# Starting each softmax sum from two tiles instead of from a copy of the first

## The diff under test

Step `j == 0` of a block no longer adds anything. Step `j == 1` adds the tiles of steps 0 and 1 into `acc`; in block 0, where step 1 leaves out the first 128 columns, these are copied from the first tile by a multiplication with ones. The counts that others wait for follow from `added`. `POOL_BLOCKS` is empty, so `on_pool(s_, 0)` is false everywhere and head 0 stays on VectorE. The memset of a column of `carry`, which nothing reads, goes.

```diff
--- before.py
+++ after.py
@@ -37,6 +37,7 @@
 MAX_ROW = P - 1
 S_RING, MX_RING, P_RING = 3, 2, 10
 WST = 4
+POOL_BLOCKS = ()
 
 
 def at_least(eng, sem, value):
@@ -168,7 +169,6 @@
         mxp = sb("mxp", [P, 2, NB, 2 * TPB, NB], F32, att)
         nmf = sb("nmf", [P, 2, TPB, 2], F32, att)
         nm = sb("nm", [P, D // (2 * TPB), 2, TPB], F16, att)
-        carry = sb("carry", [P, NMAX], F32, att)
         mrow = sb("mrow", [2 * 2 * TPB, P], F16, att)
         ones = sb("ones", [P, D], F32, att)
         att.close()
@@ -261,6 +261,7 @@
         ld_v = [sem(f"ld_v_{c}") for c in range(NB)]
         s_done, exp_done, pv_done = sem("s_done"), sem("exp_done"), sem("pv_done")
         sums = [sem("sums_a"), sem("sums_b")]
+        sums_pool_a = sem("sums_pool_a")
         mx_done, mx_read = sem("mx_done"), sem("mx_read")
         nm_ready, mrow_in = sem("nm_ready"), sem("mrow_in")
         misc_done, misc_read = sem("misc_done"), sem("misc_read")
@@ -387,24 +388,46 @@
 
         block = ctx.enter_context(nc.Block())
 
+        def on_pool(s_, hd):
+            return hd == 1 or STEPS[s_][0] in POOL_BLOCKS
+
+        def adds_at(s_):
+
+            b, j = STEPS[s_]
+            return 0 if j == 0 else 2 if (b, j) == (0, 1) else 1
+
+        def added(iv, k, hd):
+
+            par, s_ = divmod(k, NSTEP)
+            if STEPS[s_][1] == 0:
+                s_ += 1
+            same = [(x, adds_at(x)) for x in range(NSTEP) if on_pool(x, hd) == on_pool(s_, hd)]
+            s = sums[1] if hd == 1 else sums_pool_a if on_pool(s_, hd) else sums[0]
+            return s, (2 * iv + par) * sum(n for _, n in same) + sum(n for x, n in same if x <= s_)
+
         def add_up(e, eng, iv, k, hd):
 
             par, s_ = divmod(k, NSTEP)
             b, j = STEPS[s_]
+            if j == 0:
+                return
             c0 = P * max(j - TPB * b, 0)
             done = iv * PER_BODY + k
             src = PB[:, (2 * k + hd) % P_RING, c0:]
             dst = acc[:, b % 2, hd, c0:]
             e.wait_ge(exp_done, done * 2 + hd + 1)
-            if j == 0:
-
+            if j == 1:
+
+                first = PB[:, (2 * k - 2 + hd) % P_RING, :]
+                s = added(iv, k, hd)[0]
                 if not (iv == 0 and par == 0 and b < 2):
                     e.wait_ge(misc_done, sums_done(iv, par, b - 2) if b >= 2 else sums_done(iv, par - 1, b + 2))
-
-                eng.tensor_tensor(dst, src, ones[:, 0:1].broadcast_to([P, BLK]), ALU.mult).then_inc(sums[hd], 1)
+                if c0:
+                    eng.tensor_tensor(acc[:, b % 2, hd, 0:c0], first[:, 0:c0], ones[:, 0:1].broadcast_to([P, c0]), ALU.mult).then_inc(s, 1)
+                eng.tensor_tensor(dst, first[:, c0:], src, ALU.add).then_inc(s, 1)
             else:
-                e.wait_ge(sums[hd], done)
-                eng.tensor_tensor(dst, dst, src, ALU.add).then_inc(sums[hd], 1)
+                e.wait_ge(*added(iv, k - 1, hd))
+                eng.tensor_tensor(dst, dst, src, ALU.add).then_inc(added(iv, k, hd)[0], 1)
 
         NCONST = 3 + 2 + H + NB
 
@@ -640,6 +663,8 @@
             e.wait_ge(o_done, 2)
             def steps(iv, first, end):
                 for k in range(first, end):
+                    if on_pool(k % NSTEP, 0):
+                        add_up(e, g, iv, k, 0)
                     add_up(e, g, iv, k, 1)
 
             bodies(steps)
@@ -797,7 +822,7 @@
                         unit = 2 * k + hd
                         e.wait_ge(s_done, iv * (2 * PER_BODY) + unit + 1)
                         at_least(e, pv_done, iv * PER_BODY + ((unit - P_RING) // 2 + 1))
-                        at_least(e, sums[hd], iv * PER_BODY + ((unit - P_RING) // 2 + 1))
+                        at_least(e, *added(iv, k - P_RING // 2, hd))
                         a.activation(PB[:, unit % P_RING, c0:], s_bank(unit)[:, c0:], ACT.Exp,
                                      bias=bts[:, par, hd, s_:s_ + 1], scale=0.125).then_inc(exp_done, 1)
                     for i, kind, upar, what in misc_at(iv, k):
@@ -1031,7 +1056,7 @@
                     transpose_rows().then_inc(misc_done, 1)
                 else:
                     for hd in range(2):
-                        e.wait_ge(sums[hd], iv * PER_BODY + (NSTEP * upar + BLOCK_END[what]))
+                        e.wait_ge(*added(iv, NSTEP * upar + BLOCK_END[what] - 1, hd))
                         last = pe.matmul(bank(MISC)[D * hd:D * (hd + 1), :], ones[:, :], acc[:, what % 2, hd, :], start=True, stop=True)
                     last.then_inc(misc_done, 1)
 
@@ -1364,8 +1389,6 @@
             def max_read(m, r, count):
                 b, qt, hd, c, n = max_shape(m)
                 e.wait_ge(mx_done, count)
-                if c == b:
-                    v.memset(carry[:, m:m + 1], 0.0)
                 to, src = mxp[:, r, b, 2 * qt + hd, c:c + 1], mx_bank(m)[:, 0:n]
                 if c == b:
 
@@ -1410,7 +1433,7 @@
                         rows = [i for i, use in enumerate(MISC_USES) if use[1] == "row" and use[0] <= k]
                         e.wait_ge(misc_done, iv * NMISC + (rows[-1] + 2 if rows else 1))
                         negate(r, blocks, iv * (2 * NMAX) + reads, iv * 8 + (dv0 + 2 + 4 * par + {4: 1, 20: 2, 32: 4}[s_]))
-                    if not (iv == 0 and k == 0):
+                    if not (iv == 0 and k == 0) and not on_pool((k - 1) % NSTEP, 0):
                         add_up(e, v, iv, k - 1, 0)
                     if k > 0:
                         for i, kind, upar, what in misc_at(iv, k - 1):
```

## The computation

```python
q, k, v = (x @ Wq), (x @ Wk), (x @ Wv)          # 2048 tokens, 16 heads of 64
q, k = _rmsnorm(q, q_rms_w), _rmsnorm(k, k_rms_w)
bias = -dist * omega_eff * gate                  # per head and key
scores = einsum('bihd,bjhd->bhij', q, k) * scale + where(causal, bias, -inf)
attn = softmax(scores)                           # exp(s - max) / sum over the keys j
y = einsum('bhij,bjhd->bihd', attn, v) @ Wproj
```

## Baseline

| what | value |
|---|---|
| time, median of three | 1099.87 us |
| the profiled execution's own time, and its span | 1100.02 us, 1098.2 us |
| TensorE (PE) busy | 988.7 us, 90% |
| VectorE (DVE) busy | 956.8 us, 87% |
| ScalarE (ACT) busy | 661.2 us, 60% |
| GpSimd (POOL) busy | 582.5 us, 53% |
| from 500 to 700 us, within the attention | PE 197.39 of 200, DVE 191.49, ACT 130.43, POOL 110.67 |
| TensorE's granted clock from 500 to 700 us | 1.00 of full speed |

### Profiler output for the unedited kernel

One profiled execution on the slowest core, in us unless ns is written; L12 is line 12 of the kernel. 1 busy time (PEld: TensorE's weight loads), 2 busy tenths in 40 slices (PEclk: granted clock), 3 DMA queues, 4 the chain that ended last, 5 costly groups with the idle time before them and its releaser, 6 DMA issues.

```text
span 1098.2 us, 22226 instructions
## 1 busy us (share of the span) xinstructions
PE 988.7 (90%) x7704; PEld 583.1 (53%) x7704; DVE 956.8 (87%) x2053; ACT 661.2 (60%) x1122; POOL 582.5 (53%) x480
## 2 busy tenths in 40 slices
PE   1789999954699999999999999999999999898996
PEld 0567777741244545545544544544544545697664
DVE  3788899884699999999999999999999997586798
ACT  2266666640166566666666666666666667556884
POOL 3789898640146556556556456455455457401354
PEclk9889999975599999999999999999999999999997
DMA  4225444349021321321321321321311200000002
GB/s 147 72 69 159 149 146 124 115 154 223 7 59 30 93 55 32 96 49 36 92 51 39 87 52 40 91 47 39 98 41 40 73 2 2 23 1 1 1 0 77
DMA packets 91576, 74.51 MB, mean 68 GB/s; under 512 B 9266, under 2 KB 86840, under 8 KB 91480
## 3 DMA queue, kind: packets, MB, share of 16 engines
q1 hardware_dynamic: 89944, 71.16, 22.7%
q0 software_dynamic: 1536, 2.11, 0.8%
HBM read 46.64 MB, written 27.61 MB: 68 GB/s over the span
## 4 chain that ended last, share of the span: by engine, by line
PE 51%; DVE 24%; issue 12%; DMA 4%; ACT 4%; POOL 3%; SPq 1%; DVEq 1%; ACTq 0%; POOLq 0%
PE PS L1023 13%; PE PS L1005 8%; DVE acc L407 7%; DVE mxp L1375 6%; PE PS L1056 6%; PE PS L1061 6%; PE PS L1106 4%; PE PS L924 4%; PE PS L1134 3%; DMA qT_d<-STQ 2%; DVE acc L404 2%; PE PS L1035 2%; DMA E<-L_tok_special_table_dram,spec_ids 2%; PE PS L1145 1%; DVE OT L1395 1%
## 5 line engine op out<-in xcount | busy, mean ns | idle before, releaser
L801 ACT ACTIVATE PB<-PS,bts 128x512 f32<-128x512 f32 (+3 forms) x640 | 383.5, 622 | 185.4 <-PE PS L1061 169.4
L407 POOL TENSOR_TENSOR acc<-acc,PB 128x512 f32<-128x512 f32 (+3 forms) x288 | 325.9, 1131 | 217.1 <-ACT PB L801 210.8
L1023 PE MATMUL PS<-PB,V 128*64 128x512 f32 (+3 forms) x1280 | 288.1, 528 | 0.0
L1375 DVE TENSOR_REDUCE mxp<-PS 128x1 f32<-128x512 f32 x384 | 255.6, 681 | 30.0 <-PE PS L1005 29.8
L1005 PE MATMUL PS<-A,BM 128*64 128x512 f16 (+3 forms) x1280 | 235.1, 365 | 29.2 <-DMA BM<-qT_d 11.2
L407 DVE TENSOR_TENSOR acc<-acc,PB 128x512 f32<-128x512 f32 (+3 forms) x288 | 244.5, 849 | 6.1 <-ACT PB L801 5.7
L1056 PE MATMUL PS<-B,A 128*64 128x512 f16 (+3 forms) x1280 | 228.9, 349 | 4.6 <-DMA B<-mrow 4.2
L1061 PE MATMUL PS<-B,A 128*64 128x512 f16 (+3 forms) x1280 | 228.7, 349 | 0.0
L1005 PEld LDWEIGHTS PS<-A,BM 128*64 128x64 f16 x1280 | 74.3, 110 | 108.1 <-DVE mxp L1375 47.5
L1372 DVE CUSTOM_DVE_ANT_0 PS<-PS,mask_m 128x128 f32<-128x128 f32 (+3 forms) x256 | 124.2, 494 | 8.3 <-issue 8.2
L1056 PEld LDWEIGHTS PS<-B,A 128*64 128x64 f16 x1280 | 77.7, 110 | 94.4 <-issue 58.3
(11 more groups left out here) (200 smaller groups left out, 1436.4 us busy)
## 6 DMA issues: line engine op xcount, KB each, us to landing
v_d<-VS SPq DMA_DIRECT2D x16, 512.0 KB, 2.6
qT_d<-STQ SPq DMA_DIRECT2D x8, 1024.0 KB, 6.0
kT_d<-STK SPq DMA_DIRECT2D x8, 1024.0 KB, 6.2
B<-qT_d SPq DMA_DIRECT2D x32, 256.0 KB, 4.5
A<-kT_d SPq DMA_DIRECT2D x32, 256.0 KB, 2.9
V<-v_d SPq DMA_DIRECT2D x32, 256.0 KB, 3.3
A<-kT_d SPq DMA_DIRECT2D x8, 512.0 KB
BM<-qT_d SPq DMA_DIRECT2D x32, 128.0 KB, 5.4
```

Of the source, the lines that this page charges most:

```text
L407: eng.tensor_tensor(dst, dst, src, ALU.add).then_inc(sums[hd], 1)
L801: a.activation(PB[:, unit % P_RING, c0:], s_bank(unit)[:, c0:], ACT.Exp, bias=bts[:, par, hd, s_:s_ + 1], scale=0.125).then_inc(exp_done, 1)
L1023: last = pe.matmul(o_bank(b)[rows, c0:], V[:, j, rows], PB[:, (2 * k + hd) % P_RING, c0:], start=j == 0, stop=j == block_tiles(b) - 1)
L1375: v.tensor_reduce(to, src, AX.X, ALU.max).then_inc(mx_read, 1)
```

## Timing with the edit

Faster: a run takes 1.1% less time than it did.

The changed kernel takes 1087.31 us, median of six runs from 1085.77 to 1088.98, beside 1099.85 us for six runs of the kernel before: a ratio of 0.9886, 95% interval 0.9873 to 0.9899, so 12.5 us less.

The account below looks back on a forecast made before the run. VectorE and TensorE bound the attention in turn; TensorE needs 78.3 of each head pair's 81.98 us, leaving 3.7. Two thirds of that, about 2.4 us a pair, 19 us over eight pairs, gave 1081 us, between 1073 and 1092.

Parts of the forecast that it names:

- the fillings: Attention, VectorE: 32 single-column memsets per head pair counted at 0.059 us each, 1.9 us removed.
- VectorE and TensorE take turns as the bound: Attention: wide steps chain through TensorE, 2.15 us a step; at diagonal steps VectorE falls behind and takes over the chain.
- VectorE is relieved by 6.1 us per pair: Attention, VectorE: copies less a kept 128-column fill, 4.3 us, plus single-column memsets, 1.9 us, removed per head pair.
- TensorE's slack of 3.7: Attention: head pair of 81.98 us against TensorE's counted 78.3; at most 3.7 us a pair, 30 us in all, recoverable.
- The copies less the fill: Attention, VectorE: four copies of 1.20 us per pair removed, a 128-column fill of at most 0.54 kept; 4.3 us.
- GpSimd's copies are off the chain: Attention: GpSimd loses its first-tile copies too, which was claimed to be off the chain; no gain was sized.
- two thirds of a slack of 3.7 us per pair would close: Attention: of the most a faster VectorE gives back, about 2.4 us a pair, 19 us in all, would be gained.
- the ring of ten tiles might hold ScalarE up until the gain is gone: Attention: first tile stays one step longer, exponentials wait, TensorE starves; time near 1101 us; no chance of its own given.
- TensorE's floor of 78.3 us: Attention: TensorE's need per head pair, counted from columns of full-width steps, maxima, sums and masks; about 78.3 us.

## Afterwards

### Why the prediction was right in sign and range, and too large in size

The forecast was 1081 us, between 1073 and 1092, and faster; the kernel took 1087.31 us, 12.5 us less than before where 19 were forecast.

**Main cause.** The time comes from the copies of the first tile going on both engines: in the attention VectorE sets the pace of some steps, its additions shrink from 283.0 to 257.3 us, and each of the eight head pairs from 81.98 to 80.46 us. The dropped single-column memsets (the fillings) give nothing that can be told from noise: with them alone taken out, the kernel took 1098.75 us and a pair still 81.98. With GpSimd's copies gone, but VectorE's kept, it took 1090.71 us; with VectorE's gone and GpSimd's kept, 1090.96 us; both without the fillings. Beside the kernel without fillings, dropping one engine's copies, whichever, is thus worth about 8 us, and dropping the other's as well 3 to 4 us more.

**That VectorE and TensorE take turns as the bound: right.** A head pair was split at TensorE's sums at block ends into three stretches. In the one where no copy stood in the chain of waits, nothing was gained (23.83 and 23.82 us); in the two others VectorE's copies of 1.39 us left the chain, and the stretches fell by 0.90 and 0.61 us.

**That VectorE is relieved by 6.1 us per pair, more than TensorE's slack of 3.7: wrong, and this is the mis-sized term.** Measured are (283.0 - 257.3) / 8 = 3.2 us of additions and 2.6 us of busy time, less than that slack. VectorE's additions by kind, over the whole trace (a few of the changed kernel's overlap, so its column adds up to 257.5):

| VectorE's additions | before, us | changed, us | per head pair, us |
|---|---|---|---|
| copies or 128-column fills from the first tile | 38.5 | 2.2 | -4.5 |
| 512 and 384 columns, with the joins (sums of tiles 0 and 1) | 213.8 | 232.2 | +2.3 |
| 256 columns | 13.9 | 13.9 | 0 |
| 128 columns | 16.8 | 9.2 | -0.95 |

The copies less the fill were forecast at 4.3 and gave 4.5. What failed is that the joins cost 2.3 more than the additions in whose place they stand, which the forecast put at nothing, and that the fillings gave nothing of their 1.9; the 128-column additions gave back 0.95 unforeseen. In detail:

- A copy was counted with the 1.20 us of its row. Alone it takes 0.68; the rest is a wait for a GpSimd instruction that runs when it starts, and the join of 512 columns waits in the same way (1.41 us on average, where a plain addition takes 1.05). With VectorE's additions cut to one column, such an addition showed this wait bare: 0.15 us alone, 1.21 us beside GpSimd, ending within 0.01 us of GpSimd's addition. The Trainium skill, SBUF — State Buffer, section "Who interferes with whom", states that a VectorE instruction with two inputs in SBUF contends with a GpSimd instruction that reads SBUF. The trace agrees, with those 1.21 us. The wait is not for the whole instruction: a 512-column addition that waited ends 0.55 us after GpSimd's, so 0.13 of its 0.68 us are done by then.
- The fillings were counted with 0.059 us each, 1.9 us per pair. In the trace of before each lies inside the masked maximum beside it:

```profile
642.21 0.43 DVE L1372 CUSTOM_DVE_ANT_0 PS<-PS,mask_m 128x256 f32<-128x256 f32 x1
642.23 0.06 DVE L1368 MEMSET carry<- 128x1 f32 x1
```

  Put back into the changed kernel, they raised VectorE's busy time by 0.8 us and the time not measurably (1088.37 us).

**That GpSimd's copies are off the chain: wrong in effect.** GpSimd stood idle 89 us of the 200 from 500 to 700 us, and its copies are no piece of the chain. But once in each pair its copy, 1.04 us, lay just where VectorE finished a block with a 128-column addition, and stretched that from 0.28 to 1.13 us, in the chain. Without GpSimd's copies, and with all of VectorE's own work kept, VectorE's additions fell from 284.1 to 265.3 us: 6.8 us of it in the 128-column additions, and 10.4 in VectorE's own copies, half of which then started when GpSimd was at nothing.

**That two thirds of a slack of 3.7 us per pair would close: not reached, 1.52 us did.** Of a relief of 3.2 us about half became time. The time fell into the range because the range was wide: two thirds had been taken of a slack that the true relief would not have covered. With VectorE's additions cut to one column, a pair still took 79.20 us, so about 1.3 us more could be had this way; whether TensorE's floor of 78.3 us, a count of its columns, is right was not settled, since those additions still waited some 111 us for GpSimd. The gain falls off: the first 18.8 us of additions saved (284.1 to 265.3) brought 1.16 us per pair, the next 8.0 us (to 257.3) 0.36, the next 101.5 us (to one column) 1.26.

**That the ring of ten tiles might hold ScalarE up until the gain is gone: it did not.** The longer stay of a block's first tile cost little: ScalarE's waits for these releases are 3.8 us from 500 to 900 us, against 2.1 before.

### What to carry to other kernels

Where VectorE and GpSimd both add tiles from SBUF, a row's mean is work plus a wait for the other engine: take the shortest instance of the same shape as its work, and expect that the rest stays as long as the other engine's instruction runs beside it. The instruction that is waited for need not be the one that stands beside it in the program: here VectorE, a step behind, waited for GpSimd's next addition. An engine with idle time can still set the pace through such a wait, so saving on it can be worth as much as saving on the bound engine, and two such savings need not add. A short instruction that the trace shows within the span of its neighbour should be counted as free until busy time, not summed durations, says otherwise.

### What was not expected of the hardware

The wait goes both ways. With VectorE's copy put back, a GpSimd join that started 0.12 us after that copy took 1.70 us in place of 1.27:

```profile
562.88 0.69 DVE L426 TENSOR_TENSOR acc<-PB,ones 128x512 f32<-128x512 f32 x1
563.00 1.70 POOL L435 TENSOR_TENSOR acc<-PB 128x512 f32<-128x512 f32 x1 [3.64 <-ACT PB L834]
```

VectorE's copy ends at 563.57; 1.13 us of GpSimd's join come after it. The 512-column maxima, which read PSUM and write one column, keep their length whether GpSimd is at work beside them or not: all 384 take 671 to 692 ns before, 673 to 693 after.

Behind the attention 1.7 us were lost in the profiled executions. The last matmul of the last block-end sum starts at 944.1 us of 1098.2 before, and at 930.2 of 1086.0 after, so the rest took 154.1 and 155.8 us. This is not the copies' doing: in the kernel with only the fillings gone it took 1097.6 - 941.6 = 156.0 us. (Ahead of the attention the changed kernel's profiled execution was 2.1 us earlier, first sum at 307.0 against 309.1; that is not the copies' doing either, since with only the fillings gone it starts at 306.8.) TensorE's granted clock falls there, behind the pause at the attention's end, and by a different amount (windows of 5 us, busy time of each engine with instructions, clock, share of DMA, GB/s; first before, then after):

```profile
945.00:950.00 5.00, 0.73 (x4) 0.77 (x5) 2.80 (x3) 2.98 (x4) 0.81 (x7) 0.94 0.23 74
950.00:955.00 5.00, 5.00 (x33) 5.00 (x33) 1.27 (x4) 1.07 (x2) 0.00 (x0) 0.72 0.23 44
```

```profile
930.00:935.00 5.00, 0.83 (x4) 0.00 (x0) 1.69 (x2) 3.23 (x4) 0.81 (x7) 0.90 0.05 6
935.00:940.00 5.00, 4.62 (x22) 4.65 (x23) 1.36 (x2) 0.00 (x0) 0.00 (x0) 0.50 0.43 113
940.00:945.00 5.00, 5.00 (x40) 5.00 (x40) 3.38 (x8) 3.76 (x5) 0.56 (x1) 0.91 0.07 1
```

The clock is 0.72 in the slowest window before and 0.50 after, that is 1.2 GHz throughout. An estimate from these rows: what is missing to the full clock comes to 5 x (0.06 + 0.28) = 1.7 us before and 5 x (0.10 + 0.50 + 0.09) = 3.45 us after, and the 1.75 us between them are about the 1.7 us lost. With only the fillings gone the two low windows are at 0.57 and 0.74, 5 x (0.43 + 0.26) = 3.45 us as well. Why the clock stays low longer in those two kernels was not tried.
